# Second layer of the experts as 112 and 64 contracted rows in five products, the low half of the short part sharing a tile with the high half

### What does this kernel compute?

```python
def _L1_ffn_ref(x, gate_w, expert_fc1, expert_fc2, expert_proj, shared_fc1, shared_fc2, shared_proj, shared_gate_w):
    E, TOPK, F_MOE, F_SHARED = 8, 2, 176, 704
    xf = x.reshape(-1, 256)
    probs = softmax(xf @ gate_w.T)
    top_p, top_i = top_k(probs, TOPK)
    combine = zeros((n, E)).at[arange(n)[:, None], top_i].set(top_p)
    h1 = einsum('nc,efc->enf', xf, expert_fc1)
    h2 = einsum('nc,efc->enf', xf, expert_fc2)
    out_e = einsum('enf,ecf->enc', silu(h1) * h2, expert_proj)
    y = einsum('ne,enc->nc', combine, out_e)
    shared = silu(xf @ shared_fc1.T) * (xf @ shared_fc2.T) @ shared_proj.T
    return y + sigmoid(xf @ shared_gate_w.T) * shared
```

### Which lines change?

The 176 hidden values of an expert are cut into 112 and 64 instead of 88 and 88. The first part keeps its three products over 112 rows. For the second part the high half stands on partitions 0 to 63 of a tile and the low half on 64 to 127, and the weights' 64 rows are in memory on both halves; one product over 128 rows with the weights' high half gives high by high and low by high together, and a second one with the weights' low half gives high by low (and low by low, which was left out before). That is five matmuls for a tile instead of six. The copy of ScalarE and the subtraction of VectorE become two instructions each. In the shared expert the chunk of 64 rows is treated alike: VectorE writes its low half to partitions 0 to 63 of the high half's tile, whose weights were in memory on both halves already, and the chunk takes two products for each 128 tokens instead of three.

```diff
--- before.py
+++ after.py
@@ -36,7 +36,8 @@
 FC = FF // P
 NST = 64
 NE, FE, FS = 8, 176, 704
-FX = FE // 2
+FB = P // 2
+FA = FE - FB
 MC = -(-FS // P)
 FBS = (MC - 1) * P
 ML = FS - FBS
@@ -211,7 +212,7 @@
         sgx = moe_part("sgx", [P, 2, FE], F32)
         ux = moe_part("ux", [P, 2, FE], F32)
         uxh = moe_part("uxh", [P, 2, 2 * P], F16)
-        uxl = moe_part("uxl", [P, 2, 2 * P], F16)
+        uxl = moe_part("uxl", [P, 2, P], F16)
 
         zeros = wkv_part("zeros", [P, ZROWS // P * 2 * D], F16)
         n32w = wkv_part("n32w", [P, 2, GT, D], F32)
@@ -636,13 +637,17 @@
                     pe.wait_ge(yt_done, NT * (m // NG + 1))
                 else:
                     pe.wait_ge(ysum_done, m)
+            if c < MC - 1:
+                products = ((uh, wh, r_), (uh, wl, r_), (ul, wh, r_))
+            else:
+                products = ((uh, wh, slice(0, P)), (uh, wl, slice(0, P)))
             for t in range(GT):
-                for i, (us, ws) in enumerate(((uh, wh), (uh, wl), (ul, wh))):
+                for i, (us, ws, in_) in enumerate(products):
                     last = nc.tensor.matmul(ybank[:, t // 2, (t % 2) * D:(t % 2 + 1) * D],
-                                            us[r_, q % 3, t * P:(t + 1) * P],
-                                            ws[r_, O_SP + c * D:O_SP + (c + 1) * D],
+                                            us[in_, q % 3, t * P:(t + 1) * P],
+                                            ws[in_, O_SP + c * D:O_SP + (c + 1) * D],
                                             start=(c == 0 and i == 0 and t % 2 == 0),
-                                            stop=(c == MC - 1 and i == 2), skip_group_check=True)
+                                            stop=(c == MC - 1 and i == len(products) - 1), skip_group_check=True)
             if c == MC - 1:
                 last.then_inc(y_ready, 1)
 
@@ -687,9 +692,8 @@
             pe.wait_ge(ux_done, z + 1)
             if z >= 2:
                 pe.wait_ge(uxl_done, z - 1)
-            for h in range(2):
-                last = nc.tensor.transpose(mid[0:FX, 2 + i % 2, h * P:(h + 1) * P], ux[:, i % 2, h * FX:(h + 1) * FX],
-                                           ident32[:])
+            nc.tensor.transpose(mid[0:FA, 2 + i % 2, 0:P], ux[:, i % 2, 0:FA], ident32[:])
+            last = nc.tensor.transpose(mid[0:FB, 2 + i % 2, P:2 * P], ux[:, i % 2, FA:FE], ident32[:])
             last.then_inc(uxt_ready, 1)
 
         def pe_expert_project(pe, l, i, at):
@@ -697,11 +701,13 @@
             pe.wait_ge(uxl_done, z + 1)
             if z >= 2:
                 pe.wait_ge(yt_done, z - 1)
-            for h in range(2):
-                for j, (us, ws) in enumerate(((uxh, wh), (uxh, wl), (uxl, wh))):
-                    last = nc.tensor.matmul(ybank[:, i % 2, 0:D], us[0:FX, i % 2, h * P:(h + 1) * P],
-                                            ws[0:FX, bass.ds(at + (O_EX + KD * 2 * FE + h * D), D)],
-                                            start=(h == 0 and j == 0), stop=(h == 1 and j == 2))
+            first, second = uxh[:, i % 2, 0:P], uxh[:, i % 2, P:2 * P]
+            products = ((first, wh, FA, 0), (first, wl, FA, 0), (uxl[:, i % 2, :], wh, FA, 0), (second, wh, P, D),
+                        (second, wl, P, D))
+            for j, (us, ws, n, col) in enumerate(products):
+                last = nc.tensor.matmul(ybank[:, i % 2, 0:D], us[0:n, :],
+                                        ws[0:n, bass.ds(at + (O_EX + KD * 2 * FE + col), D)], start=(j == 0),
+                                        stop=(j == len(products) - 1))
             last.then_inc(yx_ready, 1)
 
         def uses_before(l, i):
@@ -886,7 +892,9 @@
                                          scale=1 / WS).then_inc(sgx_done, 1)
                 if i >= 1:
                     act.wait_ge(uxt_ready, z)
-                    nc.scalar.copy(uxh[0:FX, (i - 1) % 2, :], mid[0:FX, 2 + (i - 1) % 2, 0:2 * P]).then_inc(uxh_done, 1)
+                    nc.scalar.copy(uxh[0:FA, (i - 1) % 2, 0:P], mid[0:FA, 2 + (i - 1) % 2, 0:P])
+                    nc.scalar.copy(uxh[0:FB, (i - 1) % 2, P:2 * P],
+                                   mid[0:FB, 2 + (i - 1) % 2, P:2 * P]).then_inc(uxh_done, 1)
 
         def act_wkv_in(act, g):
             act.wait_ge(wT_ready, g + 1)
@@ -1174,8 +1182,8 @@
             def low(q):
                 r_ = rows_of(q % MC)
                 dve.wait_ge(uh_done, q + 1)
-                nc.vector.tensor_tensor(ul[r_, q % 3, :], u32[r_, q % 3, :], uh[r_, q % 3, :],
-                                        ALU.subtract).then_inc(ul_done, 1)
+                dst = ul[:, q % 3, :] if q % MC < MC - 1 else uh[0:ML, q % 3, :]
+                nc.vector.tensor_tensor(dst, u32[r_, q % 3, :], uh[r_, q % 3, :], ALU.subtract).then_inc(ul_done, 1)
 
             for i in range(2 * MC):
                 q, c = MC * m0 + i, i % MC
@@ -1224,8 +1232,10 @@
                                                    ALU.mult, ALU.mult).then_inc(ux_done, 1)
                 if 1 <= i <= NT:
                     dve.wait_ge(uxh_done, z)
-                    nc.vector.tensor_tensor(uxl[0:FX, (i - 1) % 2, :], mid[0:FX, 2 + (i - 1) % 2, 0:2 * P],
-                                            uxh[0:FX, (i - 1) % 2, :], ALU.subtract).then_inc(uxl_done, 1)
+                    nc.vector.tensor_tensor(uxl[0:FA, (i - 1) % 2, :], mid[0:FA, 2 + (i - 1) % 2, 0:P],
+                                            uxh[0:FA, (i - 1) % 2, 0:P], ALU.subtract)
+                    nc.vector.tensor_tensor(uxh[FB:P, (i - 1) % 2, P:2 * P], mid[0:FB, 2 + (i - 1) % 2, P:2 * P],
+                                            uxh[0:FB, (i - 1) % 2, P:2 * P], ALU.subtract).then_inc(uxl_done, 1)
                 if i >= 2:
                     dve.wait_ge(yx_ready, z - 1)
                     used = uses_before(l, i - 2)
@@ -2337,9 +2347,9 @@
         hidden = np.concatenate([i["L1_ffn_expert_fc1"][e], i["L1_ffn_expert_fc2"][e]], 0).T
         experts[:, e, 0:KD * 2 * FE] = cols(hidden, KD)
         down = i["L1_ffn_expert_proj"][e].T
-        for h in range(2):
-            at = KD * 2 * FE + h * D
-            experts[0:FX, e, at:at + D] = down[h * FX:(h + 1) * FX]
+        at = KD * 2 * FE
+        experts[0:FA, e, at:at + D] = down[0:FA]
+        experts[0:FB, e, at + D:at + 2 * D] = experts[FB:P, e, at + D:at + 2 * D] = down[FA:FE]
     w = np.zeros((P, WCOLS), np.float32)
     for at, part in ((O_W0, i["L0_ffn_W0"].T.reshape(KD, P, FC, P).transpose(1, 2, 0, 3).reshape(P, KD * FF)), (O_W1, cols(i["L0_ffn_W1"].T, FC)),
                      (O_SH, cols(i["L0_attn_W_shift"].T, KD)),
```

### What did one profiled run look like?

How to read it: one execution, slowest core, us unless ns; L and a number is a source line. 1 busy time by engine, 2 the same in 40 slices (tenths; PEclk the granted TensorE clock), 3 DMA queues, 4 the chain that set the end, 5 groups by cost and what they waited for, 6 DMA issues and landing times.

```text
span 963.3 us, 19167 instructions
## 1 busy us (share of the span) xinstructions
PE 849.1 (88%) x6346; PEld 495.6 (51%) x6346; DVE 628.5 (65%) x1473; ACT 498.8 (52%) x990; POOL 222.3 (23%) x243
## 2 busy tenths in 40 slices
PE   4989898888899998878699999999987788999995
PEld 2665665655577755444333333333343455677653
DVE  6688788777344447748577777767746766344466
ACT  4645454643355534453466666666656652555421
POOL 1201111355000047200231221121111363000173
PEclk9999999999999999789799999999999989999998
DMA  9399200022133323262310010011000022343244
GB/s 346 109 405 378 81 12 1 29 72 75 48 121 124 114 88 99 82 163 95 73 37 20 19 37 18 19 35 36 0 2 1 29 91 80 96 125 124 82 120 126
DMA packets 56301, 86.95 MB, mean 90 GB/s; under 512 B 7908, under 2 KB 44900, under 8 KB 56036
## 3 DMA queue, kind: packets, MB, share of 16 engines
q1 hardware_dynamic: 49648, 68.96, 21.7%
q0 software_dynamic: 6144, 16.79, 5.5%
q10 hardware_dynamic: 432, 0.17, 0.1%
HBM read 41.00 MB, written 45.35 MB: 90 GB/s over the span
## 4 chain that ended last, share of the span: by engine, by line
PE 60%; DVE 26%; ACT 6%; issue 5%; DMA 1%; POOL 1%; SPq 0%; DVEq 0%; ACTq 0%
PE mid L680 8%; PE ybank L1580 7%; PE mid L624 7%; DVE mxs L1507 6%; PE ybank L702 5%; PE ybank L641 5%; PE mid L1498 5%; PE low L1545 3%; PE low L670 3%; PE ybank L583 2%; DVE x L1212 2%; PE mid L567 2%; PE mid L691 2%; PE ybank L1545 1%; PE ybank L1402 1%
## 5 line engine op out<-in xcount | busy, mean ns | idle before, releaser
L1507 DVE TENSOR_REDUCE mxs<-mid 128x1 f32<-128x256 f32 (+7 forms) x256 | 182.3, 752 | 67.0 <-PE mid L1500 66.5
L1558 ACT ACTIVATE shared<-low 128x512 f32<-128x512 f32 (+2 forms) x192 | 91.4, 505 | 63.1 <-PE low L1545 62.8
L641 PE MATMUL ybank<-wh,shared 128*128 128x256 f16 (+1 forms) x384 | 77.1, 288 | 14.4 <-DVE shared L1177 12.1
L1223 DVE SCALAR_TENSOR_TENSOR shared<-mid,shared 128x176 f32<-128x176 f32 x78 | 26.7, 342 | 93.7 <-ACT shared L885 93.7
L680 PE MATMUL mid<-wh,shared 128*128 x312 | 85.6, 322 | 0.0
L1256 POOL DMA_INDIRECT shared<-scratch_outputs,shared x32 | 32.0, 1001 | 217.0 <-DMA scratch_outputs<-hT 208.0
L868 ACT ACTIVATE shared<-mid 128x512 f32<-128x512 f32 (+1 forms) x48 | 28.6, 596 | 99.1 <-PE mid L624 99.0
L881 ACT COPY shared<-low 128x512 f16<-128x512 f16 x78 | 45.7, 586 | 57.7 <-PE low L670 57.5
L1186 DVE SCALAR_TENSOR_TENSOR shared<-mid,shared 128x512 f32<-128x512 f32 (+1 forms) x48 | 33.2, 691 | 65.0 <-PE mid L624 44.3
L853 ACT ACTIVATE hT<-mid,small 128x512 f16<-128x512 f32 x64 | 43.2, 687 | 50.0 <-PE mid L567 49.9
L583 PE MATMUL ybank<-wh,hT 128*128 128x256 f16 x256 | 59.6, 275 | 6.7 <-DVE x L1166 6.6
(11 more groups left out here) (321 smaller groups left out, 2055.2 us busy)
## 6 DMA issues: line engine op xcount, KB each, us to landing
scratch_tokens<-shared SPq DMA_DIRECT2D x34, 512.0 KB, 7.4
stage<-in_w SPq DMA_DIRECT2D x20, 535.5 KB, 6.6
hT<-scratch_tokens SPq DMA_DIRECT2D x78, 128.0 KB, 2.0
scratch_outputs<-hT SPq DMA_DIRECT2D x78, 128.0 KB, 2.0
scratch_operands<-hT SPq DMA_DIRECT2D x48, 128.0 KB, 1.8
shared<-scratch_operands SPq DMA_DIRECT2D x16, 208.0 KB
x<-in_x SPq DMA_DIRECT2D x4, 512.0 KB, 9.4
out_x<-x SPq DMA_DIRECT2D x4, 512.0 KB, 3.0
```

The costliest lines, as they stand in the source:

```text
L641: last = nc.tensor.matmul(ybank[:, t // 2, (t % 2) * D:(t % 2 + 1) * D], us[r_, q % 3, t * P:(t + 1) * P], ws[r_, O_SP + c * D:O_SP + (c + ...
L1507: nc.vector.tensor_reduce(mxs[:, v:v + 1], flat[:, 0:(qt + 1) * P], AX.X, ALU.max).then_inc(mx_done, 1)
L1558: nc.scalar.activation(prob_t[s % 3][:, j, c0:512], s_bank[e % 3][:, c0:512], ACT.Exp, scale=1 / SS).then_inc(exp_done, 1)
```

### How long did it take before?

| | before |
|---|---|
| median of 3 runs | 965.7 us (965.13 to 966.31) |
| profiled execution, its own time | 965.07 us |
| its span | 963.3 us |
| TensorE matmul busy | 849.1 us (88%), 6346 matmuls |
| VectorE busy | 628.5 us (65%) |
| ScalarE busy | 498.8 us (52%) |
| GpSimd busy | 222.3 us (23%) |
| chain that ended last | TensorE 60%, VectorE 26%, ScalarE 6%, issue 5% |
| expert tiles, 262 to 370 us | TensorE busy 104.61 of 108 us, VectorE 53.64, ScalarE 53.10, granted clock 1.00 |
| expert tiles, 810 to 904 us | TensorE busy 89.68 of 94 us, VectorE 42.95, ScalarE 47.19, granted clock 0.98 |

### Did it help?

Faster: a run takes 0.64% less time than it did.

The changed kernel takes 959.3 us (958.3 to 961.2, 4 runs) against 965.7 us (965.1 to 966.3, 4 runs): a ratio of 0.9936, 95% interval 0.9919 to 0.9953. That is 6.4 us less, where 10.3 us less and at most 958.6 us had been forecast.

The account below looks back on a forecast made before the run. TensorE's matmuls were taken to bound the expert stretches. Savings of 8.6 us (expert tiles) and 1.0 + 1.3 us (shared expert), less 0.6 us for a growing gap, made 10.3 us: 955.4 us, between 953.5 and 958.6 us.

Parts of the forecast that it names:

- One matmul less for a tile takes away 78 x 0.11 = 8.6 us: Experts' second layer, two layers of 39 tiles: each tile's period shrinks by one 0.11 us matmul, 8.6 us less.
- The 0.6 us taken off for a gap before the next tile: Expert tiles: the gap before the next tile grows where TensorE's own issue sets the pace, costing 0.6 us.
- The shared expert's 1.0 + 1.3 = 2.3 us: Shared expert, four matmuls less per group: 1.0 us from two final groups on the chain, 1.3 us from half of six others.
- That the copies and subtractions, cut in two, stay off the path: Expert tiles: even doubled, they end by 303.82 us, before the product reading them at about 304.03; nothing taken off.
- The way to a slower kernel that was named: Expert tiles: fixed ScalarE and VectorE costs lengthen the period 0.1 us, 7.8 us more, 971.2 us in all; slower: chance 0.02.

### Why was the prediction wrong?

**The main cause of the outcome.** The gain comes from the shared expert's part of the change, 32 matmuls less. With its two-product chunk alone the kernel before ran at a ratio of 0.9934 (interval 0.9915 to 0.9953), as the whole change (0.9936). With the experts' five products alone the ratio was 1.0009 (0.9988 to 1.0029). So 78 of the 110 matmuls taken away bought nothing that can be measured, since TensorE's instruction sequencer, and not its matmuls, sets the pace of an expert tile: 2.13 us for a tile with six products and with five.

**"One matmul less for a tile takes away 78 x 0.11 = 8.6 us" failed.** This is the step that broke the forecast. The prediction held that TensorE's matmuls set the pace of the expert tiles, since the engine was 97% busy there and the chain ran through its matmuls.
```profile
L680 PEldq FUSED_REGOPS  x2: 46/46/46, 302.9 to 303.2; - x2
L680 PEldq ALU_OP  x2: 32/32/32, 303.0 to 303.3; - x2
```

```profile
L719 PEldq TENSOR_LOAD <-shared x1: 303/303/303, 302.0 to 302.0; - x1
L719 PEldq FUSED_REGOPS  x1: 151/151/151, 302.4 to 302.4; - x1
L719 PEldq SEQ_ASSERT  x1: 18/18/18, 302.6 to 302.6; - x1
```

The load starts at 302.04 us, its register operation at 302.40, its assertion at 302.61, and the first weight load of the next tile at 302.76 us: 0.72 us. In the changed kernel the same steps stand at 302.52, 302.88, 303.09 and 303.24 us: 0.72 us again. Then come eight register operations for addresses, about 0.12 us from start to start although each is recorded as 32 or 46 ns long, and waits for semaphores between them, recorded as 51 ns each. Together this is 2.13 us from one load to the next, with or without the sixth product, and nowhere in it do more than 0.36 us pass between two starts. The first weight loads of the next tile show the gap, before and after the change:

```profile
302.76 0.24 PEld L670 LDWEIGHTS low<-ident,hT 128*128 128x128 f16 x4 [0.21 <-issue]
```

```profile
303.24 0.24 PEld L675 LDWEIGHTS low<-ident,hT 128*128 128x128 f16 x4 [0.34 <-issue]
```

The two rows say that the engine waited for nothing that the profile shows, 0.21 us and then 0.34 us. The busy share of 97% hid it. A matmul of the second layer is recorded 0.27 us long and starts 0.11 us after the one ahead of it, so the last one of a tile, from 302.56 us, is recorded until 302.83 us, and the next tile's first starts at 302.79 us: a gap of 0.12 us between starts, and no idle time. In the chain the gap hides too: the four matmuls that turn the tokens have 0.34 us there, though they start 0.055 us apart, which makes 0.22 us.

The proof is the other way round: with the load and the addresses done once for a layer, the kernel before took 953.7 us and the changed one 941.0 us, and a tile 1.99 and 1.87 us, one matmul apart. With seven of the eight address operations of a tile gone and its load kept, the changed kernel took 940.6 us. With the load kept and moved behind the first layer it took 960.0 us, as the changed kernel within the measurement.

The Trainium skill, page "Perfetto Trace Analysis", section "Sequencer Loop", says that the sequencer pushes engine instructions into a queue and starts control instructions in its own microcode. The trace agrees in that its register operations and loads run while the matmuls ahead of them are still at work. That their times add up and leave the engine without work is what the runs show: 2.13 us for a tile with all of them, 1.87 us, the pace of the matmuls, with seven of eight address operations gone. The Trainium skill, page "DMA: Bandwidth & Descriptors", section "Latency and other measured facts", gives `tensor_load`, the register load, a floor of about 600 ns. This case shows 0.30 us for the instruction itself and 0.72 us from its start to the next matmul's weights.

**The 0.6 us taken off for a gap before the next tile, which grows where TensorE's own issue sets the pace, had the right mechanism at less than a tenth of its size.** The gap ahead of each tile was in the profile before. It grew by about all of the 0.11 us taken away: the two expert stretches became 0.6 us shorter and not 8.6 us, so about 8 us went into the gap. Here a gap of the engine's own issue in every tile, next to a busy share of 97%, meant that the engine was fed at the rate of its sequencer.

**The shared expert's 1.0 + 1.3 = 2.3 us were too little.** That part alone gave a ratio of 0.9934, whose interval is 4.5 to 8.2 us of 965.7 us; the medians lie 5.2 us apart. At full clock 32 matmuls are 32 x 0.11 = 3.5 us, and half of those in the six earlier groups had been left out as hidden behind VectorE. In the first of the eight groups they were hidden indeed: the next chunk starts 7.1 us after the group's last chunk in the kernel before and 7.2 us after it in the changed one, as a wait for VectorE grew from 2.27 to 2.90 us. In the third and the seventh group they were not, and the same distance went from 4.0 to 3.5 us. Taken together, the four stretches in which the shared expert works took 235.3 to 236.7 us in the profiles of the three kernels with twelve matmuls in the last chunk and 229.9 to 232.0 us in those of the five kernels with eight, 4.7 us less on average. Part of what goes beyond 3.5 us is the clock: where TensorE had stood idle for 3.7 us before the chunk, the granted clock was 0.50, and four matmuls gave 0.85 us (2.75 us for twelve, 1.90 us for eight).

How much of the 6.4 us is owed to the clock can't be settled by these runs, since low stretches lie elsewhere from one execution to the next. The changed kernel with its register load moved took 957.3 to 959.0 us in the five executions with a mean granted clock of 0.973 to 0.977, and 961.0 to 964.9 us in the five with 0.964 to 0.971. And in the profile with the shared expert's part alone 1.6 us are gained before any changed instruction has run.

**That the copies and subtractions, cut in two, stay off the path held.** In the changed kernel they end 0.9 us before the product that reads them, and with a tile at 1.87 us they still did not hold it.

**The direction was right, but mostly by another term.** About 8 of the 10.3 us had been forecast for the expert tiles, which gave 0.6 us; that 6.4 us came out is due to the shared expert's part being worth more than twice its 2.3 us, so the two errors offset each other in part. The way to a slower kernel that was named (a fixed cost on ScalarE and VectorE) did not come about.

### What carries over to other kernels?

In a loop whose addresses come from a register loaded in each iteration, add up what the engine's sequencer does (load, register operations, waits) and compare it with the engine's own work before counting a matmul that is taken away. A short wait for "issue" at the same place in each iteration was the sign here, even at 97% busy. Then fewer operations for addresses come before fewer products: in this kernel's expert tiles some 18 us went with seven of eight of them, and 0.6 us with a sixth of the second layer's products.

### What did the runs show of the hardware?

- A register operation on TensorE's sequencer, recorded as 32 or 46 ns, takes about 0.12 us from start to start. A register load takes 0.72 us from its start to the next tile's first weights, 0.30 us of it in its own row.
- In this loop such work cost by its sum and not by its place: with the load moved by six matmuls the gap moved along and was 0.35 us, against 0.34 us (960.0 us), and with seven address operations gone it vanished (940.6 us).
- Products over 112 and over 128 rows were 0.11 us apart as those over 88 had been: five took 0.55 us, six 0.66 us.
